# Keys and queries of images 1 to 3 turned by transposing DMAs on SP's queue in place of PE transposes and copies from PSUM

**Profile.** The page is one execution under the profiler, slowest core; times in us unless marked ns, Lnnn a source line. Parts: engine busy times, 40 slices in busy tenths (PEclk is TensorE's granted clock), DMA queues, the critical chain, the costliest instruction groups (busy, mean ns, idle before and its releaser), DMA issues.

```text
span 584.3 us, 14796 instructions; the slowest of 8 cores (582.1 to 584.4 us)
## 1 busy us (share of the span) xinstructions
PE 545.1 (93%) x6226; PEld 191.6 (33%) x6226; DVE 407.0 (70%) x1105; ACT 506.5 (87%) x597; POOL 186.2 (32%) x235
## 2 busy tenths in 40 slices
PE   8987999899989999999998998999989889989998
PEld 3422232233222333333322432232224322322665
DVE  5685957878866876776765877655755378486875
ACT  2069998999999998999999999999998899889742
POOL 5110010225135105126865024048710502454230
PEclk9999999999999999999999999999999999999998
DMA  4410001004420000033021000240210000000021
GB/s 107 92 37 1 1 2 37 1 1 116 142 73 2 2 3 1 1 96 122 31 61 20 2 3 1 73 136 11 85 26 1 2 1 2 2 1 1 9 38 39
DMA packets 23410, 20.22 MB, mean 35 GB/s; under 512 B 13792, under 2 KB 16040, under 8 KB 23344
## 3 DMA queue, kind: packets, MB, share of 16 engines
q1 hardware_dynamic: 22336, 18.77, 11.5%
q10 hardware_dynamic: 1008, 0.51, 0.4%
HBM read 10.81 MB, written 8.39 MB: 33 GB/s over the span
## 4 chain that ended last, share of the span: by engine, by line
PE 55%; ACT 28%; DVE 12%; POOL 3%; issue 1%; DMA 1%; SPq 0%; DVEq 0%; POOLq 0%
ACT probs L1261 27%; PE sums_acc L879 22%; PE bank L892 9%; PE scores L858 8%; PE bank L779 7%; PE scores L892 4%; POOL rstd L1400 1%; DMA sums<-in_conv_w 1%; PE sums_acc L892 1%; DVE block_stats L1660 1%; DVE context L1671 1%; PE bank L887 1%; PE bank L925 1%; POOL x L1427 0%; POOL normed L1426 0%
## 5 line engine op out<-in xcount | busy, mean ns | idle before, releaser
L1261 ACT ACTIVATE probs<-scores 128x1024 f32<-128x1024 f32 x512 | 480.5, 1057 | 43.2 <-PE scores L858 41.2
L879 PE MATMUL sums_acc<-probs,values 128*32 128x512 f32 x2048 | 264.5, 603 | 1.8 <-DVE sums L1909 1.5
L858 PE MATMUL scores<-keys_queries 32*128 32x512 f16 x1024 | 101.2, 384 | 24.3 <-ACT probs L1261 23.3
L858 PEld LDWEIGHTS scores<-keys_queries 32*128 32x128 f16 x1024 | 26.0, 91 | 156.2 <-ACT probs L1261 125.1
L879 PEld LDWEIGHTS sums_acc<-probs,values 128*32 128x32 f32 x2048 | 44.5, 108 | 75.6 <-issue 63.3
L1398 POOL TENSOR_TENSOR variance<-token_stats,eps 128x4 f32<-128x4 f32 (+1 forms) x33 | 9.7, 295 | 173.3 <-DVE token_stats L1663 165.5
L1436 POOL TENSOR_TENSOR hidden<-hidden 128x512 f32<-128x512 f32 x22 | 28.6, 1301 | 68.8 <-DVE x L2004 47.9
L779 PE MATMUL bank<-padded,w_conv 128*128 128x512 f16 x189 | 46.1, 384 | 1.0 <-DVE padded L1654 1.0
L2008 DVE TENSOR_TENSOR hidden<-bank,gates_unscaled 128x512 f32<-128x512 f32 x44 | 30.3, 688 | 22.3 <-PE bank L892 22.0
L892 PE MATMUL bank<-w_expert,normed 128*32 128x512 f16 x540 | 37.4, 379 | 1.6 <-DVE hidden L2008 1.6
L1400 POOL TENSOR_TENSOR rstd<-variance,minus_half 128x4 f32<-128x4 f32 (+1 forms) x33 | 32.4, 981 | 2.6
(11 more groups left out here) (350 smaller groups left out, 641.7 us busy)
## 6 DMA issues: line engine op xcount, KB each, us to landing
key_rows<-turned SPq DMA_DIRECT2D x12, 256.0 KB
query_rows<-turned SPq DMA_DIRECT2D x12, 256.0 KB
keys_queries<-key_rows SPq DMA_DIRECT2D x12, 256.0 KB
keys_queries<-query_rows SPq DMA_DIRECT2D x12, 256.0 KB
image<-in_x SPq DMA_DIRECT2D x3, 512.0 KB, 3.4
out_image<-image_out SPq DMA_DIRECT2D x32, 32.0 KB, 2.0
sums<-in_conv_w SPq DMA_DIRECT2D x1, 576.0 KB, 5.8
image<-in_x SPq DMA_DIRECT2D x2, 256.0 KB, 2.9
```

Source lines behind the costliest of these rows:

```text
L858: last = nc.tensor.matmul(scores[pair % 3][:, head % 2 * HALF:(head % 2 + 1) * HALF], keys[rows, quad, 128 * blk:128 * (blk + 1)], queries ...
L879: last = nc.tensor.matmul(sums_acc[STRIP * head:STRIP * (head + 1), :], values[:, blk, 8 * (quad // 2) + 2 * head + quad % 2, :], probs[:, ...
L1261: nc.scalar.activation(probs[:, at % RING, :], scores[at % 3][:, :], ACT.Exp, scale=SCORE_SCALE).then_inc(probs_ready, 1)
```

**Old kernel.**

| what | value |
|---|---|
| time, median of 3 runs | 586.85 us (585.36 to 586.99) |
| the profiled execution: time / span of its slowest core | 586.57 us / 584.3 us |
| PE busy | 545.1 us, 93% |
| ScalarE (ACT) busy | 506.5 us, 87% |
| DVE busy | 407.0 us, 70% |
| DMA packets on SP's queue | 11.5% of 16 engines' span |
| chain that ended last, by engine | PE 55%, ACT 28%, DVE 12% |

**Task.**

```python
heads = x.reshape(Bs, Ss, H, D)                     # S = 1024 tokens, H = 16, D = 8
qkv = _qz_ring(heads + rx_theta)                    # products of cosines
q = jnp.transpose(qkv, (0, 2, 1, 3))
scores = jnp.einsum('bhsd,bhtd->bhst', q, q) / np.sqrt(D)
attn = jax.nn.softmax(scores, axis=-1)
ctx = jnp.einsum('bhst,bhtd->bhsd', attn, q)
ctx = jnp.transpose(ctx, (0, 2, 1, 3)).reshape(Bs, Ss, Es)
attn_out = ctx @ w_comb.T + b_comb
x1 = _ln(x + attn_out, g1, beta1)
```

**Modification.** The jobs "key" leave PE's and DVE's lists. SP now waits for the halves, and issues eight transposing DMAs (128x128 f16, 32 KB each) for each half of the heads, straight from `halves` into `turned`. The spill of a half waits until its eight transposes have landed. The transposes of the second half are issued before the move of the first.

```diff
-    at_groups("keys", "key", (40, 0, 0), (42, 1, 0)),       # steps 1 and 2
-    at_groups("keys", "key", (45, 0, 0), (46, 1, 0)),       # step 0
...
+            def turn_keys(which, at):
+                sp.wait_ge(spill_done[which], 16 * MOVES * (at - 1))
+                for blk in range(BLOCKS):
+                    piece = halves[:, HEADS * blk + 8 * which:HEADS * blk + 8 * which + 8, :, :]
+                    sp.dma_start_transpose(turned[:, which, 128 * blk:128 * (blk + 1)],
+                                           piece.rearrange("p h v d -> p (h v d)")).then_inc(keys_flipped[which], 16)
-            def spill_keys(which):
+            def spill_keys(which, at):
+                sp.wait_ge(keys_flipped[which], 16 * BLOCKS * at)
...
                 if "keys" in stages:
                     at = step + OFFSET["keys"]
-                    sp.wait_ge(job_taken, base + where["key", 0, 0] + 1)
-                    spill_keys(0)
+                    sp.wait_ge(halves_ready, at)
+                    turn_keys(0, at)
+                    spill_keys(0, at)
+                    turn_keys(1, at)
                     sp.wait_ge(spill_done[0], 16 * MOVES * at)
                     move_keys(0)
-                    sp.wait_ge(job_taken, base + where["key", 1, 0] + 1)
-                    spill_keys(1)
+                    spill_keys(1, at)
...
-                elif kind == "key":                          # PE
-                    if i == 0:
-                        pe.wait_ge(halves_ready, at)
-                    for blk in range(BLOCKS):
-                        piece = halves[:, HEADS * blk + 8 * i:HEADS * blk + 8 * i + 8, :, :]
-                        last = nc.tensor.transpose(to[:, :].bitcast(F16)[:, 128 * blk:128 * (blk + 1)],
-                                                   piece.rearrange("p h v d -> p (h v d)"), ident16[:])
...
-                elif kind == "key":                          # DVE
-                    taken(nc.vector.tensor_copy(turned[:, i, :], frm[:, :].bitcast(F16)))
...
                         for part in due("split"):
+                            if part == 0:
+                                for which in range(2):
+                                    wait(dve, keys_flipped[which], 16 * BLOCKS * (keyed - 1))
                             split_products(part)
```

More of the change, by code:

```diff
@@ L550, in conv_hybrid @@
         keys_moved = [sem(f"keys{n}_moved") for n in range(2)]
+        keys_flipped = [sem(f"keys{n}_flipped") for n in range(2)]
         values_ready = [sem(f"values{n}_ready") for n in range(2)]
@@ L1954, in before_that @@
                     wait(dve, semaphore, value)
-                if kind == "key":
-                    before_that(spill_done[i], 16 * MOVES * (at - 1))
-                elif kind == "tokens":
+                if kind == "tokens":
                     before_that(x2_ready, 2 * (at - UNROLL) + 2)
```

**Effect.** The kernel now needs 2.7% more time.

The kernel takes 602.38 us (median of 4 runs) against 586.92 us before: 1.0272 of the time before, 95% interval 1.0253 to 1.0291, some 16 us slower. In some executions of these kernels one die ran at a lower granted clock and the time was longer: they stand in the medians given here but not in the ratios, and the third experiment has a single execution without them, so its cores are also compared one by one, on the other die.

What follows compares the result with a forecast made beforehand. The prediction took ScalarE's exponentials to set the pace where the change acts, with added latency on SP's queue tightest in step 0. It summed 0 to 2 us lost and up to 1 us won to 588 us, 584.5 to 604 in 8 of 10 cases.

Steps and rivals of the forecast that it cites:

- Taking six key jobs off PE and DVE wins at most 1 us, as ScalarE sets the pace there: Where the change acts: six key jobs, 3.7 us on PE, lie nearly all off the path; at most 1 us won.
- Steps 1 and 2 have about 18 us more and lose nothing: Steps 1 and 2 split nine groups earlier than step 0, which gives SP's queue about 18 us more there.
- A transpose costs SP 1.15 us, as a plain DMA behind others does: SP's queue, step 0: 1.15 us per transpose, an estimate; 9.2 us per eight, first eight by about 136 us.
- The moved keys are there about 5 us after the last move is issued: Step 0: moves issued by 151 us, moved keys there by 156 or 157, in time for image 1's first scores.
- the prediction's own sum: SP's queue, step 0: first eight by about 136 us, spills 3 us, second eight until 148.5, moves issued by 151.
- Image and stacked weights come just as step 1 begins, at 164 to 165 us: Behind step 0's moves: second spill some 5 us, fourth image's load, nine stacking DMAs 6.10 us; landed about 164 to 165.
- The point forecast, 588 us: Whole kernel: 588 us; chances 0.13 faster by over 0.3%, 0.43 within 0.3%, 0.44 slower by over 0.3%.
- The way to slower that was named: Step 0: at 2 us a transpose, 16 take 14 us longer, paid waiting for keys and stacked weights; about 600 us.

Runs made afterwards that it cites:

- the third experiment: Changed kernel with, in step 0 alone, the first move, fourth image's load and stacking DMAs put ahead of the second eight transposes: 588.82 us, single execution, no interval.

**Why the prediction failed in its sizes and held in its mechanism.**

The main cause: in step 0 of the changed kernel, sixteen transposing DMAs hold SP, whose queue issues the other DMAs in order, for 24 us (10.1 and 14.3 us) in a stretch that ends in two deadlines. The keys must be written to DRAM (the spill) and read back (the move); the move, the fourth image and the stacked weights behind it are issued 13 to 16 us later than before, and all come too late. On the slowest core PE waited 10.7 us for the keys, 2.5 us for the weights and 3.5 us for DVE, which had stood 19.1 us for the image. With step 0 alone put back to PE transposes the time was that of the kernel before (585.13 us, ratio 0.9994, 0.9984 to 1.0004), so the loss is made by the change in step 0 and nowhere else.

- *Taking six key jobs off PE and DVE wins at most 1 us, as ScalarE sets the pace there.* It held for the four that a run shows alone: with only steps 1 and 2 changed the ratio was 0.9994.
- *Steps 1 and 2 have about 18 us more and lose nothing.* It held, by the same run: in step 1 the move started 7 us later than before and nothing waited for it.
- *A transpose costs SP 1.15 us, as a plain DMA behind others does.* This step failed, above all for the second eight. The first eight took 1.26 us each, 10.1 us, and landed by 138.6 us where 136 was said; the landing, 2.3 us after the last issue began, was not in the sum. The second eight took 14.3 us where 9.2 was said: six took 1.23 or 1.24 us each, but the first two, issued while the spill was on the DMA engines, 2.84 and 3.74 us. The moves were issued by 159 us, not 151.
- *The moved keys are there about 5 us after the last move is issued.* This failed by more: they came 12.8 us after it on the slowest core, at 171.8 us where 156 to 157 was said, and 11.4 to 13.0 us after it on the eight cores. The 5 us was read from a spill, which ran at 165 GB/s. A move of the same megabyte ran at about 100 GB/s, in the kernel before too, where its second move had the queue to itself. With only transposes behind the move the keys still came 11.6 us after the last issue, so the next spill, issued right behind it, explains about 1 us. With 11.6 us in place of 5 the prediction's own sum would have had the keys at 162 to 163 us (an estimate), already past the 161.6 us at which the kernel before used them.
- *Image and stacked weights come just as step 1 begins, at 164 to 165 us.* They came at 176.5 and 178.4 us. The image was issued only at 164.8 us and landed 11.7 us later, behind the move and the spill; issued ahead of the move, in another run, it landed 3.5 us after its issue.
- *The point forecast, 588 us.* It was 14 us too low, though the chances were even (0.43 for no change, 0.44 for slower). The forecast gave a transpose, which no row priced, the dearer of two prices of plain DMAs, and by its own sum the weights came with nothing to spare. The way to slower that was named, 2 us a transpose and about 600 us, had the two waits right. But the transposes took 6 us more than forecast (24.4 against 18.4 us), not 14; the rest came from the landing behind the last issue, which it did not name. That its 600 us lie so near the measured time is in part luck.

One piece was not in the sum: the clock. PE stood from 161 us, and the granted clock, 1.00 (2.4 GHz) until 164 us, was 0.50 (1.2 GHz) from 165 to 174 us. It was 1.00 from 175 to 178 us, after PE had worked on two groups, 0.50 again from 179 to 188 us, after PE had stood for the weights, and 1.00 from 189 us on. In the kernel before it was 1.00 there throughout on that core. At the lower level four score matmuls took 0.61 us in place of 0.40, and one group followed the next after 2.41 us instead of 1.7 to 1.9. By the distances between groups in these stretches, after and before, that is about 2.3 of the 18 us that the slowest core lost (an estimate).

The two waits overlap, and that decides what a repair is worth. With the first move put ahead of the second eight transposes the time stayed at 602.14 us, since the weights now came 13.8 us late; with image and weights put ahead of the move it was 601.09 us, since the keys came 16.4 us late; with both ahead of the second eight it was 588.82 us in one execution. Each half of the repair alone gives next to nothing.

The Trainium skill, "DMA: Bandwidth & Descriptors", section "Rules for kernel authors", advises to coalesce many small transfers into one large one, since under 64 KB mostly overhead is paid. The trace agrees as far as SP's time goes: nine plain DMAs of 8 KB held SP for 6.10 us, some 0.68 us each, a plain one of 256 KB for 0.59 us, and a transpose of 32 KB, another kind of DMA, for 1.26 us.

What stays open is the last 3.5 us of the kernel with both ahead. In its profile DVE waited 3.8 to 5.4 us for the image on the six cores whose mean clock was 0.997 or more. Two of them, at 1.00, took 582.7 and 582.9 us, as before; the other four, at 0.997, took 584.6 to 585.7 us. In the execution of 588.82 us three cores at 1.00 took 583.1 to 583.5 us and the two slowest, at 0.994, 586.5 and 587.0 us. So the rest goes with the clock, next to short waits, but no run took these waits away.

**What to carry to other kernels.**

A queue that issues in order is an engine with a deadline: before moving work onto it, list what stands behind that work and when each of these is due, and take the slack of the tightest place, not of the steady state. Latency read from a write to DRAM doesn't hold for the read back of the same bytes: price each transfer by a row of its own, from its last issue to the first instruction that uses it. When several late things wait for one queue, a repair of one can show next to nothing until all are repaired, so change their order together.

**What the runs showed of the hardware that was not expected.**

A transposing DMA of a 128x128 f16 block held the issuing queue for 1.26 us with the queue free, with 2.3 us from issue to landing, while the sixteen DMA engines were at an 11% share and 25 GB/s: the time on the queue is the cost, not the transfer. Two transposes issued while 1 MB of plain DMAs was on the engines held the queue for 2.84 and 3.74 us.

A megabyte written to DRAM and the same megabyte read back in another layout had different paces: 165 GB/s at a 62% share of the DMA engines against about 100 GB/s at 26 or 27%. The second was the same with the queue to itself and with other DMAs issued behind it. What is issued behind such a read lands late: the image's 512 KB landed 11.7 us after their issue behind the move and a spill, and 3.5 us after it when they went ahead of the move.
